# A transformer block on eight cores: weights laid out by the host, loads without waits, roundings moved up, a root on pointer scalars and products in PSUM

## The chip, the cores and the metric
The kernel runs on one Trainium2 chip, on all 8 cores, with no exchange between them: each core takes 8 of the 64 sequences (512 tokens) and has its own copy of all weights in its memory. The metric is the device time in microseconds of the slowest core, as the median of several executions. Everything below is about the slowest core of the profiled execution, core 7.

## The reference
For each sequence of 64 tokens with 288 channels, and one conditioning vector of 288:

```
ada = silu(cond) @ W_ada + b_ada                      # six pieces of 288
h   = layernorm(x) * (1 + scale_msa) + shift_msa
q, k, v = split(h @ W_qkv + b_qkv), 16 heads of 18
x   = x + gate_msa * (softmax(q k^T / sqrt(18)) v @ W_proj + b_proj)
h   = layernorm(x) * (1 + scale_mlp) + shift_mlp
x   = x + gate_mlp * (gelu(h @ W_fc1 + b_fc1) @ W_fc2 + b_fc2)      # 288 -> 1152 -> 288
```

All tensors are fp32. The layernorms have eps 1e-6 and no weights of their own.

## The kernel before, in words
**Tiles.** The 512 tokens of a core are 4 tiles of 128 (two sequences each), in two halves of two tiles. Channels lie in three blocks: 128, 128, and the remaining 32 repeated four times over the partitions ("rest").

**Split products.** The large products run in fp32r. Each weight and each activation is split into a rounded high part and a low part (the difference): ScalarE writes the high part (`split_hi`, L409; `t1_hi`, L432; `t2_hi`, L468), GpSimd or VectorE the low part (L356, L366, L549; `t1_lo`, L613; `t2_lo`, L707). A product then takes seven passes (`PASSES`, L54), the seventh for the rest block; fc2 takes three per chunk.

**First stage.** SyncE (`sp`) issues the loads in order: conditioning, first half of x, bias and first third of W_ada, the q/k part of W_qkv (rest copies, bias, two blocks), second half of x, the v part, the rest of W_ada, W_proj. TensorE transposes the conditioning vectors (L999), multiplies them with W_ada (L1018) and transposes the result (L1022); VectorE takes scales and shifts from PSUM (L759, L760). Meanwhile VectorE computes the row statistics of the first half, `statistics` (an inverse root by an integer seed and three Newton steps), normalises (L591, L592), and then computes the row sums of the second half (`sums(1)`, L755, which waits for the load) ahead of L759. TensorE transposes the normalised tiles (L830), VectorE modulates them (L604, L607), ScalarE rounds them (L432), with three weight roundings ahead of the first of these in its queue (L485), and q/k products begin (L859). The second half follows the same way.

**Attention.** The order on every engine is written out by hand (`q_and_k(1, n)` mixed with `scores`, `transpose_probs`, `weigh_values`, `transpose_outputs`, `project`; from L1033). Three PSUM banks (`ring`) are handed round in the order `RING_ORDER`; `claim` waits until the user three places before has been read (`released`, L191). Ahead of each group of scores, transposes and weighings TensorE runs a product on constants, `keep_warm` (L911), which computes nothing that is used. The conditioning's other four pieces are computed in `late_conditioning` (L904), copied by ScalarE (L416), stored to memory, and read back repeated over the partitions (L316) as `gate_a`, `mod_b`, `gate_b`.

**Second norm.** VectorE's order mixes softmax parts, `add_attention` (product with the gate L674, add L676), `ln2_sums`, `statistics` for tiles 0 and 1 one at a time (other work is put between the Newton steps through `between`), then `ln2` (L685, L690, L695). fc1's and fc2's weights share one staging area with W_qkv (`mlp_stage`), so their loads wait: fc1's on SyncE until the v subtraction is done (L319), fc2's on GpSimd's queue, each behind the subtraction of one fc1 block (L370). ScalarE's roundings of them are spread from L509 to L533.

**MLP.** TensorE: `up(0, ...)`, `down(0)`, transposes of tiles 2 and 3 (`transpose_second_norm`), `down(1)`, `up(1, ...)`, `down(2)`, `down(3)`. ScalarE applies gelu (L478) and rounds (L483); GpSimd subtracts for the first half (L387), VectorE for the second (L811). GpSimd computes x2 + gate * b_fc2 into `x_sb` (L379, L381); `add_mlp` multiplies by the gate (L720) and adds (L724); SyncE stores in halves of a tile (L334).

## Time and profile before
| what | value |
|---|---|
| median of 3 executions | 116.24 us (116.22 to 117.72) |
| the profiled execution | 117.12 us |
| its span on the slowest core (core 7) | 115.3 us (the other cores: 112.3 to 114.8) |
| busy in the span | TensorE 98.9 us (86%), VectorE 70.8 (61%), ScalarE 53.9 (47%), GpSimd 41.9 (36%) |
| moved by DMA | 10.53 MB in 6438 packets |

The span runs from the first to the last instruction of the core; 1.8 us of the profiled time lie around it. Names of engines in the rows: PE is TensorE's products, PEld its weight loads, DVE VectorE, ACT ScalarE, POOL GpSimd, SP SyncE; L with a number is the line of the kernel.

### The profile page before, as it was taken

The page shows a single profiled execution, that of the slowest core. Times are in us where ns is not written, and L with a number is a line of the kernel's source. Part 1 is how long each engine was busy: PE and PEld are TensorE (multiplying, and loading weights), DVE is VectorE, ACT ScalarE, POOL GpSimd, SP SyncE. Part 2 cuts the span into 40 slices and gives each one's busy share as a digit, 9 for nine tenths or more (in the row PEclk, how much of TensorE's full clock was granted, in tenths as well). Part 3 has the DMA queues.
Part 4 walks back from the last instruction along what each step waited for, and adds up shares of the span by engine and source line. Part 5 has one row for each costly group of instructions (what it writes and reads, how often), then busy time and mean ns, then how long its engine had stood idle before and what let it go on. Part 6 is the DMA issues. An engine that isn't in the chain of part 4 may idle for free.

```text
span 115.3 us, 2453 instructions; the slowest of 8 cores (112.3 to 115.3 us)
## 1 busy us (share of the span) xinstructions
PE 98.9 (86%) x965; PEld 82.3 (71%) x965; DVE 70.8 (61%) x199; ACT 53.9 (47%) x111; POOL 41.9 (36%) x43
## 2 busy tenths in 40 slices
PE   4944838999999999999977939999999499999970
PEld 2314607998768898976853928586999399999960
DVE  5685089876392343038999999365999953542320
ACT  5000719057929285692094447145992113992000
POOL 7930351900000009288658000605588990000000
PEclk9999678599999999999999997699999998888887
DMA  1989996698300378995250000000000011000001
GB/s 37 222 198 265 242 225 156 199 315 144 114 6 13 85 200 218 198 213 143 83 159 0 0 0 0 0 6 0 0 0 3 0 57 51 0 0 0 22 29 51
DMA packets 6438, 10.53 MB, mean 91 GB/s; under 512 B 750, under 2 KB 4281, under 8 KB 6428
## 3 DMA queue, kind: packets, MB, share of 16 engines
q1 hardware_dynamic: 5996, 8.91, 30.7%
q0 software_dynamic: 432, 1.48, 6.6%
q8 instruction: 7, 0.11, 0.4%
q14 instruction: 3, 0.02, 0.1%
HBM read 9.76 MB, written 0.63 MB: 90 GB/s over the span
## 4 chain that ended last, share of the span: by engine, by line
PE 57%; DVE 22%; DMA 8%; issue 5%; SPq 3%; ACT 2%; DVEq 0%
PE ring L859 13%; PE ring L988 10%; PE ring L885 9%; DMA x_sb<-in_x 8%; PE ring L972 5%; PE score L927 5%; PE pv L950 3%; DVE rstd L581 3%; PE ring L895 2%; DVE newton L577 2%; DVE x L676 2%; DVE newton L573 2%; DVE probs L626 2%; DVE stats L553 2%; PE score L830 2%
## 5 line engine op out<-in xcount | busy, mean ns | idle before, releaser
L366 POOL TENSOR_TENSOR wfc<-mlp_stage,wfc 128x864 fp32r<-128x864 f32 (+2 forms) x6 | 13.9, 2317 | 34.3 <-ACT wfc L409 34.1
L859 PE MATMUL ring<-tok,wqkv 128*128 128x256 f32 x112 | 16.4, 306 | 2.4 <-ACT tok L432 2.4
L859 PEld LDWEIGHTS ring<-tok,wqkv 128*128 128x128 f32 x112 | 15.3, 208 | 4.0 <-issue 3.4
L885 PE MATMUL ring<-tok,wfc 128*128 128x256 f32 x126 | 16.6, 294 | 0.1
L885 PEld LDWEIGHTS ring<-tok,wfc 128*128 128x128 f32 x126 | 16.0, 203 | 0.7 <-ACT g L478 0.4
L988 PE MATMUL ring<-wfc,g_hi 128*128 128x288 f32 x72 | 15.3, 308 | 0.0
L988 PEld LDWEIGHTS ring<-wfc,g_hi 128*128 128x128 f32 x72 | 12.3, 204 | 0.0
L478 ACT ACTIVATE g<-ring,bfc 128x256 f32<-128x256 f32 x18 | 8.4, 468 | 7.3 <-PE ring L885 7.0
L911 PE MATMUL score<-warm 128*128 128x512 bf16 x26 | 9.9, 492 | 1.5 <-DVE warm L726 1.5
L988 PE MATMUL ring<-wfc,g_lo 128*128 128x288 f32 x36 | 11.0, 307 | 0.0
L451 ACT ACTIVATE probs<-probs 128x512 f32<-128x512 f32 x8 | 5.0, 629 | 10.2 <-DVE probs L626 10.1
L927 PEld LDWEIGHTS score<-qkt 18*64 18x64 f32 x256 | 8.1, 133 | 2.0 <-issue 2.0
L927 PE MATMUL score<-qkt 18*64 18x64 f32 x256 | 9.2, 220 | 0.0
L972 PE MATMUL ring<-wproj,ot 126*128 126x288 f32 (+1 forms) x24 | 8.3, 472 | 0.9 <-ACT ot L464 0.9
L387 POOL TENSOR_TENSOR g_lo<-g,g_hi 128x256 fp32r<-128x256 f32 x9 | 6.6, 736 | 6.6 <-ACT g_hi L483 6.4
L356 POOL TENSOR_TENSOR wqkv<-mlp_stage,wqkv 128x576 fp32r<-128x576 f32 (+1 forms) x4 | 4.2, 1054 | 10.4 <-ACT wqkv L409 10.1
L483 ACT ACTIVATE g_hi<-g 128x256 fp32r<-128x256 f32 x18 | 7.5, 418 | 0.6
L436 ACT ACTIVATE qkt<-ring 128x512 f32<-128x512 f32 x8 | 4.7, 595 | 6.0 <-PE ring L859 6.0
L619 DVE TENSOR_REDUCE row_max<-score 128x8 f32<-128x512 f32 x8 | 5.5, 686 | 3.0 <-PE score L927 3.0
L988 PEld LDWEIGHTS ring<-wfc,g_lo 128*128 128x128 f32 x36 | 7.3, 203 | 0.0
L972 PEld LDWEIGHTS ring<-wproj,ot 126*128 126x128 f32 (+1 forms) x24 | 4.4, 212 | 3.5 <-issue 1.8
L626 DVE TENSOR_TENSOR probs<-score,row_max 128x512 f32<-128x512 f32 x8 | 5.5, 690 | 2.2 <-PE pt L937 1.9
(113 smaller groups left out, 171.5 us busy)
## 6 DMA issues: line engine op xcount, KB each, us to landing
mlp_stage<-in_L_cond_W_fc POOLq DMA_DIRECT2D x3, 432.0 KB, 3.8
mlp_stage<-in_L_cond_W_fc SPq DMA_DIRECT2D x2, 576.0 KB, 4.7
ada_space<-ada_scratch SPq DMA_DIRECT2D x4, 288.0 KB, 9.3
ada_space<-ada_scratch SPq DMA_DIRECT2D x2, 576.0 KB, 10.1
ada_space<-in_L_cond_W_ada SPq DMA_DIRECT2D x1, 972.0 KB, 11.7
ada_space<-in_L_cond_W_ada SPq DMA_DIRECT2D x1, 648.0 KB, 8.0
x_sb<-in_x SPq DMA_DIRECT2D x2, 288.0 KB, 6.3
mlp_stage<-in_L_cond_W_qkv SPq DMA_DIRECT2D x2, 288.0 KB, 8.0
```

Source lines behind the costliest of these rows:

```text
L366: pool.tensor_tensor(lo, raw, hi, ALU.subtract).then_inc(s_w_lo, 1)
L387: pool.tensor_tensor(g_lo[:, c, :], g32[:, c % 2, :], g_hi[:, c, :], ALU.subtract).then_inc(s_g_lo[0], 1)
L478: nc.scalar.activation(g32[:, c % 2, :], bank("fc1", g_, c)[:, 0:HT], ACT.Gelu_apprx_tanh, bias=bfc1[:, c:c + 1]).then_inc(s_gelu, 1)
L483: nc.scalar.activation(g_hi[:, c, :], g32[:, c % 2, :], ACT.Copy).then_inc(s_g_hi, 1)
L619: v.tensor_reduce(row_max[:, b, :], score[b][:, :].rearrange("p (n k) -> p n k", k=L), AXIS_X, ALU.max).then_inc(s_max, 1)
L626: v.tensor_tensor(probs[:, 4 * b:4 * b + 4, :].rearrange("p c (s k) -> p c s k", s=2), score[b][:, :].rearrange("p (c s k) -> p c s k", s= ...
L859: last = mm(to[:, which * HT:(which + 1) * HT], wqkv[:, of_w, cols(which * GROUPS + n)], tok[:, of_tok, half(g_)], start=k == 0, stop=k == ...
L885: last = mm(to[:, 0:HT], wfc1[:, of_w, cols(n)], tok[:, of_tok, half(g_)], start=k == 0, stop=k == len(PASSES) - 1)
L911: mm(place[:, :], warm[:, 0:P], warm[:, :], start=True, stop=True)
L927: last = mm(score[b][odd * L:(odd + 1) * L, at:at + L], qkt[rows, c, 0, seq], qkt[rows, c, 1, seq], start=True, stop=True)
L972: last = mm(to[:, 0:C], ot[0:rows, t % 2, n, :], wproj[0:rows, n, :], start=n == 0, stop=n == 2)
L988: last = mm(to[:, 0:C], a[:, c, cols(t % TH)], wfc2[:, w, c, :], start=c == 0 and a is g_hi and w == 0, stop=c == FC - 1 and a is g_lo)
```

## The change
The host lays every weight out as it will lie in SBUF (the rest block already repeated, biases in its rows, W_proj already ordered by heads), x and the output as partition by tile, and the conditioning vectors transposed and padded; each block is then one load of long rows. Staging for q/k and v and for fc1 is separate; fc2 takes over the q/k and v staging. All loads but fc2's are issued without a wait; fc2's wait on SyncE until the q/k and v subtractions are done, ahead of the stores of the late conditioning. The conditioning transposes on TensorE go, and silu is applied in place. ScalarE's roundings of fc1 and fc2 move up, from L509 to L533 into the stretch from the first `take_qk(1, 0)` to `exp(2, 0)`. The row sums of x's second half move behind `t1_lo(0, 2)`. The root handles each tile's column by itself, with tensor_scalar instructions that take their other factors as per-partition scalars. The products with the gates stay in PSUM. The fc2 bias goes in as a product of ones with the two-part bias. Ten of the keep-warm products go; the first warming is 24 in one piece. h has half its size, and down(1) runs ahead of the transposes of tiles 2 and 3.

```
-WARM_UP, WARM_UP_MORE, WARM_UP_LAST = 5, 10, 3
+WARM_UP, WARM_UP_LAST = 24, 3
...
             if kind == "fc2":
-                return s_fc2, (n[0] + 1) * len(PARTS)
+                return s_y, (n[0] + 1) * len(PARTS)
             if kind == "ada":
-                return s_ada_row, 4
+                return s_ada_row, 1
...
-            return {"v": s_v, "ot": s_ot, "pr": s_pr}[kind], n[0] + 1
+            return {"v": s_v, "ot": s_ot, "pr": s_x2}[kind], n[0] + 1
...
+            sp.dma_start(cond_t[0:KADA, :, :], cond).then_inc(s_cond, 16)
             load_x(0)
+            sp.dma_start(wada_first[KADA:KADA + 1, 2, :], b_ada[0:2 * C].unsqueeze(0)).then_inc(s_ada_first, 16)
+            sp.dma_start(wada_first[0:KADA, :, :], w_ada_first).then_inc(s_ada_first, 16)
+            for n in range(3):
+                sp.dma_start(qk_stage[:, n, :], w_qk[n]).then_inc(s_qk_ld[n], 16)
             load_x(1)
+            sp.dma_start(v_stage[:, :, :], w_v).then_inc(s_v_ld, 16)
+            sp.dma_start(wada_late[KADA:KADA + 1, 2, :], b_ada[2 * C:ADA].unsqueeze(0)).then_inc(s_ada_late, 16)
+            sp.dma_start(wada_late[0:KADA, :, :], w_ada_late).then_inc(s_ada_late, 16)
+            for n in range(3):
+                sp.dma_start(fc1_stage[:, n, :], w_fc1[n]).then_inc(s_fc1_ld[n], 16)
+            sp.dma_start(wproj[:, :, :], w_proj).then_inc(s_proj_ld, 16)
+            for n, chunks in enumerate(fc2_groups):
+                sp.wait_ge(s_w_lo, 2 if n < 2 else 4)
+                sp.wait_ge(s_qkv_lo, 1 if n < 2 else 2)
+                sp.dma_start(fc2_stage[n], w_fc2[:, chunks, :]).then_inc(s_fc2_ld[n], 16)
...
+            pool.memset(bfc2_row[:, :], 0.0).then_inc(s_zero, 1)
+            pool.memset(ones[:, :].bitcast(F32), 1.0).then_inc(s_zero, 1)
...
-            pool.dma_start(bfc1[:, :], b_fc1.rearrange("(c p) -> p c", p=P), allow_slow_non_contiguous=True).then_inc(s_bias, 16)
-            pool.dma_start(bfc2_row[:, :], b_fc2.unsqueeze(0).to_broadcast([P, C])).then_inc(s_bias, 16)
+            pool.dma_start(bfc1[:, :], b_fc1).then_inc(s_bias, 16)
+            pool.dma_start(bfc2_row[0:2, :], b_fc2.unsqueeze(0).to_broadcast([2, C])).then_inc(s_bias, 16)
...
-            nc.scalar.activation(cond_sb[:, :], cond_sb[:, :], ACT.Silu).then_inc(s_silu, 1)
-            act.wait_ge(s_cond_tr, 1)
+            nc.scalar.activation(cond_t[0:KADA, :, 0:B], cond_t[0:KADA, :, 0:B], ACT.Silu).then_inc(s_cond_t, 1)
...
             for n in range(GROUPS):
                 take_qk(0, n)
+            act.wait_ge(s_bias, 16 * 2)
+            nc.scalar.activation(bfc2[:, :], bfc2_row[:, :], ACT.Copy).then_inc(s_bfc2, 1)
...
             take_qk(1, 0)
+            split_hi(QKV_SPLIT, QKV_SPLIT + 1)
             take_pt(0, 0)
             take_qk(1, 1)
             exp(1, 0)
             take_pt(0, 1)
-            split_hi(QKV_SPLIT, QKV_SPLIT + 1)
+            split_hi(QKV_SPLIT + 1, QKV_SPLIT + 2)
             exp(1, 1)
             take_qk(1, 2)
             take_pt(1, 0)
+            split_hi(QKV_SPLIT + 2, FC1_SPLIT)
             take_qk(1, 3)
             take_pt(1, 1)
-            split_hi(QKV_SPLIT + 1, QKV_SPLIT + 2)
+            split_hi(FC1_SPLIT, FC1_SPLIT + 1)
             take_v(2)
             take_ot(0)
-            split_hi(QKV_SPLIT + 2, FC1_SPLIT)
+            split_hi(FC1_SPLIT + 1, FC1_SPLIT + 2)
             exp(2, 0)
+            split_hi(FC1_SPLIT + 2, ALL_SPLIT)
             exp(2, 1)
-            split_hi(FC1_SPLIT, FC1_SPLIT + 2)
...
+            def statistics(which, tiles, k, between=()):
+                def of_each(operation):
+                    nonlocal k
+                    for t in tiles:
+                        operation(t, slice(t, t + 1)).then_inc(step, 1)
+                    k += len(tiles)
+                    if between:
+                        between.pop(0)()
+                    dve.wait_ge(step, k)
...
+                of_each(lambda t, at: v.tensor_scalar(minus_half[:, at], var_eps[:, at], -0.5, None, ALU.mult))
+                for _ in range(NEWTON):
+                    of_each(lambda t, at: v.tensor_scalar(newton[:, at], rstd[:, at], rstd[:, at], minus_half[:, at], ALU.mult, ALU.mult))
+                    of_each(lambda t, at: v.tensor_scalar(rstd[:, at], newton[:, at], 1.5, rstd[:, at], ALU.add, ALU.mult))
...
             def add_attention(t):
-                v.tensor_tensor(u_tmp[:, t % 2, :], bank("pr", t)[:, 0:C], gate_a[:, t, :], ALU.mult).then_inc(s_pr, 1)
+                u = bank("pr", t)[:, 0:C]
+                v.tensor_tensor(u, u, gate_a[:, t, :], ALU.mult).then_inc(s_pr, 1)
                 dve.wait_ge(s_pr, t + 1)
-                v.tensor_tensor(x2[:, t, :], x_sb[:, t, :], u_tmp[:, t % 2, :], ALU.add).then_inc(s_x2, 1)
+                v.tensor_tensor(x2[:, t, :], x_sb[:, t, :], u, ALU.add).then_inc(s_x2, 1)
...
             def add_mlp(t):
-                u = u_tmp[:, t % 2, :]
+                u = bank("fc2", t)
                 for part in PARTS:
-                    v.tensor_tensor(u[:, part], bank("fc2", t)[:, part], gate_b[:, t, part], ALU.mult).then_inc(s_fc2, 1)
-                dve.wait_ge(s_x3, t + 1)
+                    v.tensor_tensor(u[:, part], u[:, part], gate_b[:, t, part], ALU.mult).then_inc(s_fc2, 1)
...
             normalise(1)
-            sums(1)
...
             t1_lo(0, 2)
-            statistics(0, TH, TH, steps, [lambda: rest_lo(QK_SPLIT, v_raw, v_place), fill_ones])
+            sums(1)
+            statistics(0, range(TH, NT), steps, [lambda: rest_lo(QKV_SPLIT - 1, v_raw, v_place), fill_ones])
...
-                keep_warm(score[b], KEEP_WARM)
+                if p >= TH:
+                    keep_warm(score[b], KEEP_WARM)
...
             def down(t):
                 to = claim("fc2", t)
+                if t == 0:
+                    pe.wait_ge(s_bfc2, 2)
+                mm(to[:, 0:C], ones[:, :], bfc2[:, :], start=True, stop=False)
...
             down(0)
+            down(1)
             transpose_second_norm(2)
             transpose_second_norm(3)
-            down(1)
             up(1, 0, FC)
```

`transpose_probs` and `weigh_values` have the same condition on their keep-warm product. ScalarE copies the late conditioning with one instruction instead of four, the "plus one" coming from a per-partition bias. GpSimd's `add_fc2_bias` is gone.

## Rows read from the trace of the kernel before

**Rows 1.** Stretches, core 7: us, busy time of each engine, granted clock, DMA share, GB/s
```profile
core 7: us, PE busy (x) PEld busy (x) DVE busy (x) ACT busy (x) POOL busy (x), PEclk, DMA share, GB/s
38.90:51.80 12.90, 12.90 (x194) 11.27 (x192) 4.02 (x11) 9.36 (x15) 5.78 (x3) 1.00 0.91 201
51.80:61.20 9.40, 8.02 (x123) 5.85 (x121) 8.62 (x15) 4.24 (x7) 6.46 (x6) 1.00 0.41 119
69.00:75.90 6.90, 6.80 (x58) 5.03 (x58) 3.99 (x17) 3.54 (x6) 2.00 (x1) 0.75 0.00 0
```

**Rows 2.** The chain in order of time, its beginning: start us, us, what
```profile
5.21 9.54 DMA x_sb<-in_x
```

**Rows 3.** Timeline 0 to 27 us: start, us, engine line op names, waits in brackets
```profile
4.04 3.06 PE L911 MATMUL score<-warm 128*128 128x512 bf16 x10
...
10.21 1.51 PE L1018 MATMUL pv<-ada_space,cond_t 96*32 96x128 f32 x36 [3.11 <-DMA ada_space<-in_L_cond_W_ada]
...
12.09 0.62 PE L1022 MATMUL pt<-ident,probs_t 128*128 128x128 f32 x2 [0.37 <-ACT probs_t L403]
12.09 1.82 ACT L409 ACTIVATE wqkv<-mlp_stage 128x576 fp32r<-128x576 f32 x3
...
15.51 0.16 DVE L759 TENSOR_SCALAR mod_t<-pt 128x16 f32<-128x16 f32 x1
...
16.84 0.42 ACT L432 ACTIVATE tok<-probs 128x256 fp32r<-128x256 f32 x1 [2.92 <-DVE probs L607]
...
25.18 0.37 DVE L592 TENSOR_SCALAR h<-x_sb,moments,rstd 128x96 f32<-128x96 f32 x1
...
26.42 0.60 PE L830 MATMUL ring<-ident,h 128*128 128x128 f32 x4
```

**Rows 4.** Stretches of 1 us, columns as in rows 1: DMA share and GB/s at the end
```profile
8.00:9.00 1.00, 0.00 (x0) 0.00 (x0) 0.83 (x6) 0.00 (x0) 0.00 (x0) 1.00 1.05 226
23.00:24.00 1.00, 1.00 (x11) 1.00 (x10) 0.83 (x6) 0.84 (x2) 0.24 (x1) 1.00 1.05 403
```

**Rows 5.** The chain, keep-warm products in it, first and last of ten
```profile
29.56 0.23 PE score L911
...
49.16 0.21 PE pv L911
```

**Rows 6.** Timeline 52 to 76 us
```profile
54.22 1.94 DVE L676 TENSOR_TENSOR x<-x_sb,u_tmp 128x288 f32<-128x288 f32 x1
...
59.05 4.16 POOL L366 TENSOR_TENSOR wfc<-mlp_stage,wfc 128x864 fp32r<-128x864 f32 x2 [2.13 <-ACT wfc L409]
...
59.34 1.73 DVE L577 SCALAR_TENSOR_TENSOR newton<-newton,var_eps 128x1 f32<-128x1 f32 x1
...
61.59 1.63 DVE L581 SCALAR_TENSOR_TENSOR rstd<-newton,rstd 128x1 f32<-128x1 f32 x1
...
64.65 0.16 DVE L581 SCALAR_TENSOR_TENSOR rstd<-newton,rstd 128x1 f32<-128x1 f32 x1
...
65.42 0.46 DVE L674 TENSOR_TENSOR u_tmp<-ring,ada_space 128x288 f32<-128x288 f32 x1
...
65.91 0.46 DVE L676 TENSOR_TENSOR x<-x_sb,u_tmp 128x288 f32<-128x288 f32 x1
...
68.45 0.39 DVE L660 TENSOR_TENSOR o_sb<-pv,rden 64x36 f32<-64x36 f32 x2
...
75.89 2.08 PE L885 MATMUL ring<-tok,wfc 128*128 128x256 f32 x14
```

**Rows 7.** Timeline 91 to 92 us
```profile
91.27 0.52 PE L830 MATMUL score<-ident,h 128*128 128x128 f32 x3 [1.61 <-DVE h L695]
...
91.71 0.60 ACT L468 ACTIVATE tok<-score 128x512 fp32r<-128x512 f32 x1 [4.59 <-PE score L830]
```

**Rows 8.** The chain at 92 us, products of down(1)
```profile
91.78 3.60 PE ring L988 x27
```

**Rows 9.** DMA issues: what, count, KB each, median us from issue to landing
```profile
ada_space<-ada_scratch SPq DMA_DIRECT2D x4, 288.0 KB, 9.3
...
bfc_row<-in_L_cond_b_fc POOLq DMA_DIRECT2D x1, 144.0 KB, 7.7
```

More of the change, by code:

```diff
@@ L10 @@
 from contextlib import ExitStack
-from itertools import islice
 import concourse.bass as bass
@@ L234, in v_raw @@
         def v_raw(rows, n):
[L235 removed]
+            return v_stage[rows, n, :]
         def v_place(rows, k):
@@ L263, in _ @@
         def _(sp):
-            w_ada_v = w_ada.rearrange("(k p) n -> p k n", k=3)
-            def load_ada(part, done):
-                sp.dma_start(wada[0:KADA, :, part], w_ada_v[:, :, part]).then_inc(done, 16)
-            def load_rest(place, w, done):
-                for r in range(REP):
-                    sp.dma_start(place[r * REM:(r + 1) * REM], w[2 * P:C, :]).then_inc(done, 16)
             def load_x(g_):
                 tiles = slice(g_ * TH, (g_ + 1) * TH)
-                sp.dma_start(x_sb[:, tiles, :], x_t[tiles].rearrange("t p c -> p t c")).then_inc(s_x[g_], 16)
@@ L291, in _ @@
-            load_qkv(slice(0, 2 * C), s_qk_ld)
-            load_x(1)
-            load_qkv(slice(2 * C, 3 * C), s_v_ld)
-            load_ada(slice(2 * C, 3 * C), s_wada[1])
-            load_ada(slice(3 * C, ADA), s_wada[2])
-            by_parity = w_proj.rearrange("(j two d) n -> two j d n", two=2, d=D)
-            for which in range(2):
-                sp.dma_start(wproj[0:WIDE, which, :], by_parity[which, 0:7]).then_inc(s_proj_ld, 16)
-            sp.wait_ge(s_proj_zero, 1)
-            for which in range(2):
-                sp.dma_start(wproj[which * GAP:which * GAP + D, 2, :], by_parity[which, 7]).then_inc(s_proj_ld, 16)
@@ L333, in _ @@
                     sp.wait_ge(s_y, t * len(PARTS) + n + 1)
-                    sp.dma_start(out_t[t][:, part], x2[:, t, part]).then_inc(s_out, 16)
+                    sp.dma_start(out[:, t, part], x_sb[:, t, part]).then_inc(s_out, 16)
             sp.wait_ge(s_out, 16 * NT * len(PARTS))
@@ L413, in ada_rows @@
                 act.wait_ge(ready["ada"], 1)
-                for j in range(4):
-                    rows = slice(j * GAP, j * GAP + B)
-                    nc.scalar.activation(ada_sb[rows, :], bank("ada")[rows, 0:C], ACT.Identity,
-                                         bias=1.0 if j == 2 else 0.0).then_inc(s_ada_row, 1)
+                act.wait_ge(s_plus, 4)
+                nc.scalar.activation(ada_sb[0:3 * GAP + B, :], bank("ada")[0:3 * GAP + B, 0:C], ACT.Identity,
+                                     bias=plus_one[0:3 * GAP + B, :]).then_inc(s_ada_row, 1)
             def modulate_rest():
@@ L751, in _ @@
             sums(0)
-            steps = statistics(0, 0, TH, 0)
+            steps = statistics(0, range(TH), 0)
             normalise(0)
             normalise(1)
-            sums(1)
             dve.wait_ge(s_mod_tr, 1)
@@ L801, in _ @@
             ln2_sums(3)
-            statistics(1, TH, TH, steps)
+            statistics(1, range(TH, NT), steps)
             ln2(2)
@@ L987, in down @@
                     for a, w in ((g_hi, 0), (g_hi, 1), (g_lo, 0)):
-                        last = mm(to[:, 0:C], a[:, c, cols(t % TH)], wfc2[:, w, c, :], start=c == 0 and a is g_hi and w == 0,
+                        last = mm(to[:, 0:C], a[:, c, cols(t % TH)], wfc2[:, w, c, :], start=False,
                                   stop=c == FC - 1 and a is g_lo)
```

255 lines of the change are left out of this document (112 added, 143 removed).

## The prediction, made before the changed kernel was run

> **What bounds the kernel now.** I read the stretch view first, then the chain of waits, then the timeline where the chain changes hands. From 38.9 to 51.8 us TensorE is busy for all 12.90 us at full clock [rows 1], and the chain there is TensorE alone, as it is back to 18.8 and again in the MLP. Elsewhere it is not. In the beginning the chain runs through the load of the second half of x, 9.54 us from issue to landing [rows 2]: VectorE sits in that wait, and the scales of the first norm, transposed into PSUM by 12.71, are first touched at 15.51, so the first token rounding starts at 16.84 [rows 3] and the first q/k product behind it. From 51.8 to 61.2 TensorE has 8.02 busy us of 9.40 and VectorE 8.62 [rows 1]; the chain is VectorE's, and several of its small instructions are ten times too long [rows 6]. In the MLP TensorE stands 1.61 us for the second norm's last tile [rows 7]. All times are core 7's, the slowest. This execution took 117.12 us, 1.8 more than its span of 115.3; the median is 116.24, 0.88 less, and what I find comes off both.
>
> **Start.** The first modulation weights hold TensorE until 10.21 [rows 3]. Their queue place stays (997 KB up to their end, 974 now), so I leave that. The conditioning transposes go; 24 warming products replace 15, of which ten took 3.06 us [rows 3]: from 1.46 on they end between 8 and 9.5, ahead of 10.2. The scales are transposed at 12.71 as now. VectorE, no longer held by x's second half ("late row sums"), takes them 2.8 us earlier and has the first block modulated by 14.1. Next in line is ScalarE: ahead of the first token rounding its queue has three weight roundings, which ended at 13.91, 0.61 us each [rows 3], when the last q/k block had come. The last of the new three has 96 KB more ahead of it, 0.4 us at the 226 GB/s that the queue moved then [rows 4]. So 14.3 instead of 16.84: 2.6 us. SP's queue shrinks from 30 load issues to 18, but the DMA share was 1.05 at 8 us [rows 4]: the engines were full, and earlier issue alone brings nothing. Bounds of the rate: 226 GB/s in one stretch, 403 with fc1's 4.6 KB rows in another [rows 4]; at the second, modulation weights and q/k blocks would both be 2 us earlier; at 200 GB/s, as slow below the first as I can argue, 1 us later. I take the first, being that of the same stretch with all cores loading.
> The moved sums cost VectorE 0.8 us later, and the root has ten steps of two one-column instructions instead of twelve of one (0.27 for 0.2: 0.4 more). The second half's normalisation ended at 25.55 and TensorE came for it at 26.42 [rows 3]: 0.9 of cover for 1.2. I charge 0.2 (0 to 0.6). Start: 2.4 us.
>
> **Keep-warm products.** Ten go (scores, transposed probabilities, weighing; tiles 0 and 1). Each has 0.21 to 0.32 us of the chain for itself, first at 29.56, last at 49.16 [rows 5]; 2.5 together. What is late next is ScalarE: before 52 us it gets three more weight roundings, 0.9 to 1.2 us each by their columns, and loses three small copies of the conditioning rows. Its queue laid against TensorE's, the tightest are the second tile's probabilities, copied 0.5 us before they are weighed, and the first outputs, 0.7 before the projection. I take 2.3 (1.0 to 2.5).
> Waits are added. ScalarE waits for both MLP biases before it rounds one. The load of that row, now of two partitions instead of 128, landed 7.7 us after issue [rows 9]; issued at 20, it comes between 22 and 28, and ScalarE at 24.6. Behind it are the Exp table, both v copies and the second half's token rounding; the v bank is wanted 4 us after its copy's old end, so a stall of 3 fits. VectorE's subtraction for the low bias part (0.5 us) is on nobody's path. On SP the stores and spreads of the conditioning rows now stand behind the fc2 loads and their waits for weight subtractions (done by 20). All 7.5 MB at 226 GB/s are through by 35; two us for the stores and 9.3 for a spread [rows 9] make 47; the gate is wanted at 48.7 by the new clock.
>
> **Second norm, 51.8 to 75.9.** GpSimd's weight subtractions follow the roundings: six of at least 2.1 us (two took 4.16, [rows 6]), started 5 us earlier and no longer waiting for loads, over by about 55 of this stage's clock. In the old trace they lie over VectorE's chain: the add of tile 0 takes 1.94 us instead of 0.46, root steps 1.73 and 1.63 instead of 0.16, the last ending at 63.2 with GpSimd's pair [rows 6]. That is 4.6 us, part of it waited for anyway. Laid out again: that add ends at 54.7; the last tile's scores bind VectorE until 59.7; maximum and subtraction 1.4, seven small steps 1.4: 62.5. Add, sums and tile 2's outputs end at 65.8, against 68.84 [rows 6]. Norms and the last outputs, 5.2: 71.0. TensorE transposes them, 0.75, and starts fc1 at 71.8 instead of 75.89 [rows 6]: 4.1 us. If the clock there is 0.75 again [rows 1], transposes, weighing and projection take 0.9 more: 3.2. I take 3.8.
> The skill speaks to two edits here. By the Trainium skill (SBUF — State Buffer, Who interferes with whom) a VectorE instruction with two SBUF inputs blocks on a GpSimd instruction that reads SBUF, and one with a single SBUF input outside the two-port modes does not; with the first half the long rows agree [rows 6], the second no row of before shows, and by it the root on pointer scalars keeps 0.16 a step whatever GpSimd does. By the Trainium skill (VectorE: DVE Perf Modes, The TRN2 errata) a PSUM source costs 62 cycles more than an SBUF one, 65 ns on each of about five adds on the path, by estimate 0.3 us lost. Here the product from PSUM and the undisturbed add from SBUF both took 0.46 [rows 6]; the measurement decides. Products written to PSUM have no row: between nothing and, as for an output elsewhere, 0.05 each; I charge nothing.
>
> **MLP.** Out go the wait of 1.61 [rows 7] and GpSimd's eight bias instructions, which were beside the path. As down(1) now comes before the transposes, nothing covers the rounding after them: 0.60 on ScalarE [rows 7], and after two pairs of products 0.2 more for the low part: 0.85. The bias product adds four matmuls of 0.133 (27 took 3.60, [rows 8]): 0.54. 1.61 - 0.85 - 0.54 = 0.2. Releasing fc2's bank after the add costs at most 0.1. The third and fourth root lies behind down(0) and down(1), 7 us of cover: should pointer scalars not dodge GpSimd at all, the rival that the change doesn't do what it says, it would still cost nothing, 107.5.
> The rest I cost at nothing: h at half size waits only for transposes long done, the projection weights come 30 us early, the new memsets end by 8 us, before the modulation weights; without that cover they would cost under 1 us.
>
> **Sum.** 2.4 + 2.3 + 3.8 + 0.2 = 8.7. 117.12 - 8.7 = 108.4 for the profiled execution; 116.24 - 8.7 = 107.5.
>
> **Rivals.** A: contiguous loads land faster. For it the 403 GB/s [rows 4], against it that few loads were queued then. Start 4.4 instead of 2.4: 105.5. B: the covers are too thin: last q/k block 0.6 later, normalisation 0.6, 1.0 of ScalarE's stall coming through, low clock in the norm 0.6; 2.8 back, 110.3. C: everything queued at once makes x and the modulation weights 4 us later: start -1.6, keep-warm 2.3, norm 0.8, MLP 0.2, 1.7 in all: 114.5, no change. Against it, the queue was full already. D, slower: the clock. Without warming products from 29 to 50 us TensorE falls to 1.2 GHz. It has full clock there now and 0.75 in the mean where VectorE holds it up [rows 1]. Twenty us of TensorE work remain; 13 of them at half clock add 13 us: 120.5. Slower by over 2% begins at 11. Against it, TensorE has no gaps in that stretch.
>
> **Numbers.** Forecast 0.61 (105.8 to 109.5), A 0.14, B 0.18, C 0.04, D 0.03. The range takes in A and B with their spread, 104.2 to 111.2. About 2% is what a measurement of this kernel tells from no change: faster 0.93, same 0.04, slower 0.03.
>
> **What would show it.** Right: scales taken within 0.2 us of their transposition; first token rounding near 14.3; VectorE's sums finding x landed; no warming product from 27 to 47; ScalarE's wait for the bias under 3 us with TensorE not waiting; adds under 0.5 us and one-column root steps under 0.2; GpSimd idle in the second norm; fc1 starting 8.5 us earlier; a gap of TensorE of 0.8 after the last norm's transposes. Wrong: modulation weights after 11 us, TensorE waiting for ScalarE's copies between 30 and 48, granted clock under 1 there, long root steps beside GpSimd.

## The result, and the profile after

The changed kernel takes 107.69 us (median of 4, 107.27 to 118.98), the kernel before 116.91 in the same session. The ratio is 0.920 (95% interval 0.909 to 0.930): faster; 107.5 were forecast. (Between these medians lie 9.2 us and not the 8.7 forecast, as the kernel before is 0.67 slower here than the 116.24 that the forecast starts from.) The profiled execution took 107.27 us with a span of 105.5 on core 2 (the others 103.6 to 105.5). In some executions one core or several run at a lower clock and the whole takes some per cent more; the medians include these executions, the ratios leave them out.

One core's end says little here: cores with a stretch at a low clock end later. So I compare medians over the eight cores. Each column is worked out from every core's timeline (median of the eight differences; the first column is the median moment of the first q/k product, the last that of the end of TensorE's last product).

| us, median of 8 cores | first q/k product at | q/k to first score | scores, all | last score to fc1 | fc1 to last product | last product at |
|---|---|---|---|---|---|---|
| before | 16.74 | 12.18 | 30.59 | 16.06 | 34.09 | 110.24 |
| changed | 14.46 | 13.70 | 27.64 | 11.65 | 33.79 | 101.60 |

So 8.6 us: the first scores come only 0.3 us sooner, the stretch of scores gives 2.7 between the medians of its ends (28.70 to 28.38, 59.29 to 56.27), the stage to fc1 4.8, the MLP 0.8 (differences of the medians of each moment; two cores of before have a mean granted clock of 0.82 from the second half's fc1 to the end, which takes them 1.7 us longer, and the usual core gives 34.09 - 33.79 = 0.3). The total was forecast as 8.7, but by 2.4, 2.3, 3.8 and 0.2.

Stretches of core 2 after; columns us, busy time by engine, granted clock, DMA share and GB/s, against [rows 1].

```profile
core 2: us, PE busy (x) PEld busy (x) DVE busy (x) ACT busy (x) POOL busy (x), PEclk, DMA share, GB/s
25.60:29.30 3.70, 3.67 (x16) 3.39 (x18) 1.93 (x6) 2.47 (x5) 0.00 (x0) 0.54 0.73 237
29.30:48.85 19.55, 19.30 (x334) 17.46 (x335) 8.77 (x20) 14.65 (x25) 9.43 (x4) 1.00 0.56 110
48.85:68.40 19.55, 18.25 (x231) 13.77 (x235) 16.42 (x51) 9.44 (x17) 4.56 (x3) 1.00 0.09 20
...
58.00:69.00 11.00, 9.86 (x112) 7.74 (x115) 10.08 (x38) 5.75 (x11) 0.00 (x0) 1.00 0.01 1
...
85.50:89.00 3.50, 2.69 (x21) 2.15 (x19) 2.16 (x6) 1.12 (x3) 0.00 (x0) 1.00 0.02 5
```

From 29.3 to 48.9 TensorE is busy 19.30 of 19.55 us at full clock without the ten warming products. But in the first row the 14 products of the values run at a mean granted clock of 0.54, close to the lower of the two levels, 1.2 and 2.4 GHz. That is so on four of the eight cores (3.16 to 3.65 us for these products); on the other four they take 2.12.

The timeline of the start, core 2 after, against [rows 3]: start us, us, engine line op names, wait in brackets.

```profile
9.50 1.51 PE L967 MATMUL pv<-ada_space,cond_t 96*32 96x128 f32 x36 [0.82 <-DMA ada_space<-in_w_ada_first]
...
11.38 1.83 ACT L352 ACTIVATE wqkv<-qk_stage 128x576 fp32r<-128x576 f32 x3
...
11.95 0.17 DVE L705 TENSOR_SCALAR mod_t<-pt 128x16 f32<-128x16 f32 x1 [1.64 <-PE pt L971]
...
12.13 2.78 POOL L324 TENSOR_TENSOR wqkv<-qk_stage,wqkv 128x576 fp32r<-128x576 f32 x2 [4.97 <-ACT wqkv L352]
...
12.88 0.85 DVE L549 TENSOR_TENSOR probs<-probs,mod_t 128x256 f32<-128x256 f32 x1
...
13.76 0.42 ACT L374 ACTIVATE tok<-probs 128x256 fp32r<-128x256 f32 x1 [0.56 <-DVE probs L549]
...
14.21 0.98 DVE L555 TENSOR_TENSOR tok<-probs,tok 128x256 fp32r<-128x256 f32 x1
...
14.44 1.31 PE L809 MATMUL ring<-tok,wqkv 128*128 128x256 f32 x6 [1.08 <-ACT tok L374]
...
17.80 0.82 DVE L498 BATCH_NORM_STATS2 stats<-x_sb 128x6 f32<-128x288 f32 x2
...
20.85 0.45 DVE L522 TENSOR_SCALAR newton<-rstd,minus_half 128x1 f32<-128x1 f32 x2
21.33 0.34 DVE L523 TENSOR_SCALAR rstd<-newton,rstd 128x1 f32<-128x1 f32 x2
...
24.27 0.30 PE L780 MATMUL ring<-ident,h 128*128 128x128 f32 x1 [1.18 <-DVE h L534]
...
25.63 3.65 PE L845 MATMUL ring<-wqkv,tok 128*128 128x288 f32 x14
```

The same step on two SBUF arrays and the same products of the values, core 7 before:

```profile
16.38 0.42 DVE L607 TENSOR_TENSOR probs<-probs,mod_t 128x256 f32<-128x256 f32 x1
...
27.46 2.10 PE L895 MATMUL ring<-wqkv,tok 128*128 128x288 f32 x14
```

The scales are taken as they are transposed (11.95), x has landed before its sums (17.80, no wait), and the first token rounding is at 13.76. The gain is lost behind it: with GpSimd's subtractions under way, VectorE's steps on two SBUF arrays take 0.85 and 0.98 (L549, L555) instead of the 0.42 of core 7 before (the seven other cores of before have one or two such steps too, 0.56 to 1.27 each); the root's pairs of instructions, one for each tile, take 0.45 and 0.34; TensorE waits 1.18 us for the second half, and then does the values at the low clock, 3.65 us instead of 2.10.

The second norm, core 2 after, against [rows 6]:

```profile
58.88 0.28 DVE L522 TENSOR_SCALAR newton<-rstd,minus_half 128x1 f32<-128x1 f32 x1
59.20 0.21 DVE L523 TENSOR_SCALAR rstd<-newton,rstd 128x1 f32<-128x1 f32 x1
...
60.00 0.47 DVE L615 TENSOR_TENSOR ring<-ring,ada_space 128x288 f32<-128x288 f32 x1
60.50 0.45 DVE L617 TENSOR_TENSOR x<-x_sb,ring 128x288 f32<-128x288 f32 x1
...
68.42 0.83 PE L835 MATMUL ring<-tok,wfc 128*128 128x256 f32 x5
```

No step is long any more and fc1 starts at 68.42 instead of 75.89. GpSimd has nothing to do from 58 to 69 us (the row of that stretch above). Two edits are the first to be asked, and the experiments must say which it was: the roundings are earlier, and the forms of VectorE's instructions are new (a root on pointer scalars, that is, factors read one per partition, and products left in PSUM).

### The profile page after: what moved, and what is told of

It reads as the page before. It is cut to its first block, busy times and chain, and to the rows that moved or that the text cites. A ratio compares the mean times of both kernels' runs of the same rounds, so it can differ in the third digit from the quotient of the medians.

```text
span 105.5 us, 2447 instructions; the slowest of 8 cores (103.6 to 105.5 us)
## 1 busy us (share of the span) xinstructions
PE 93.7 (89%) x960; PEld 78.5 (74%) x965; DVE 65.5 (62%) x223; ACT 52.7 (50%) x108; POOL 32.7 (31%) x33
## 4 chain that ended last, share of the span: by engine, by line
PE 61%; DVE 23%; DMA 7%; issue 4%; ACT 1%; SPq 1%; DVEq 0%
PE ring L944 14%; PE ring L835 13%; PE score L878 8%; DMA ada_space<-in_w_ada_first 7%; PE ring L809 7%; PE ring L845 4%; PE ring L925 3%; PE pt L889 3%; DVE newton L522 3%; DVE tok L555 2%; DVE rstd L523 2%; PE pv L903 2%; PE ring L854 1%; PE pv L967 1%; DVE wqkv L494 1%
## 5 line engine op out<-in xcount | busy, mean ns | idle before, releaser
L809 PE MATMUL ring<-tok,wqkv 128*128 128x256 f32 x112 | 15.3, 286 | 2.0 <-ACT tok L374 1.4
L835 PE MATMUL ring<-tok,wfc 128*128 128x256 f32 x126 | 15.8, 283 | 0.8 <-ACT tok L410 0.7
L809 PEld LDWEIGHTS ring<-tok,wqkv 128*128 128x128 f32 x112 | 13.6, 188 | 3.8 <-issue 2.0
L835 PEld LDWEIGHTS ring<-tok,wfc 128*128 128x128 f32 x126 | 14.9, 189 | 1.7 <-issue 1.3
L944 PE MATMUL ring<-wfc,g_hi 128*128 128x288 f32 x72 | 14.4, 295 | 0.0
L333 POOL TENSOR_TENSOR wfc<-fc_stage,wfc 128x1152 fp32r<-128x1152 f32 (+1 forms) x3 | 7.9, 2648 | 19.6 <-ACT wfc L352 19.6
L944 PEld LDWEIGHTS ring<-wfc,g_hi 128*128 128x128 f32 x72 | 11.5, 188 | 0.0
L861 PE MATMUL score<-warm 128*128 128x512 bf16 x29 | 9.0, 457 | 1.5 <-DVE warm L668 1.5
L861 PEld LDWEIGHTS score<-warm 128*128 128x128 bf16 x31 | 3.4, 114 | 6.0 <-issue 2.5
L761 DVE TENSOR_TENSOR g_lo<-g,g_hi 128x256 fp32r<-128x256 f32 x9 | 3.8, 426 | 3.9 <-ACT g_hi L425 3.9
## 6 DMA issues: line engine op xcount, KB each, us to landing
qk_stage<-in_w_fc SPq DMA_DIRECT2D x2, 432.0 KB, 13.2
```

The costliest lines, as they stand in the source:

```text
L333: pool.tensor_tensor(lo, raw, hi, ALU.subtract).then_inc(s_w_lo, 1)
L809: last = mm(to[:, which * HT:(which + 1) * HT], wqkv[:, of_w, cols(which * GROUPS + n)], tok[:, of_tok, half(g_)], start=k == 0, stop=k == ...
L835: last = mm(to[:, 0:HT], wfc1[:, of_w, cols(n)], tok[:, of_tok, half(g_)], start=k == 0, stop=k == len(PASSES) - 1)
L861: mm(place[:, :], warm[:, 0:P], warm[:, :], start=True, stop=True)
L944: last = mm(to[:, 0:C], a[:, c, cols(t % TH)], wfc2[:, w, c, :], start=False, stop=c == FC - 1 and a is g_lo)
```

## The experiments

The ratios are to the kernel before on the same chip. "The stage" is the time from the last score to fc1. The table of stages is continued at the end of this section.

**The changed kernel again, and the sums moved back.** The first run is the changed kernel as it is.

> The changed kernel itself, as the yardstick for the runs beside it on this chip: 107.7 us, 8.0% (6.7 to 9.4) under the kernel before. What is asked of its profile is the half clock over the values' product of the first norm (14 products in 3.65 us at a granted clock of 0.54 on core 2): if it belongs to the kernel, an episode of one to three microseconds below 0.8 lies somewhere in 14 to 30 us on nearly every core again, and the values end near 29.3; if it was a chance of one execution, they end near 27.8 and the time is near 106.

Ratio 0.928 (0.911 to 0.945), median 108.14. Cores 1 and 2 kept full clock all along and began the scores at 26.63 and 27.09, 13.18 and 13.24 us after their first q/k product; the other six, each below full clock in the mean between q/k and scores (0.87 to 0.98), at 27.73 to 28.87. But only on three of these six (3, 5 and 6) does the low clock lie over the values, which then take 3.36 to 3.63 us instead of 2.12 and make the stretch 14.26 to 14.66. On the other three it costs nothing (13.22 to 13.26): their scores are late because their q/k products were (14.48 to 15.61), and the low clock lies where TensorE would have waited for VectorE anyway (core 0 waits 0.39 us for the second half, core 1 1.59). So the episode over the values comes again, though not on nearly every core as I had asked, and costs up to about 1.5 us. Nothing that I ran says what brings it: a wait of TensorE stands ahead of it, but cores 1 and 2 have that wait too (1.59 and 1.18 us).

```
+            sums(1)
             dve.wait_ge(s_mod_tr, 1)
...
-            sums(1)
             statistics(0, range(TH, NT), steps, ...
```

> The second half's row sums and square sums go back to where the kernel before had them, ahead of the modulation's offsets, so that VectorE stands before them until the token block has landed (13.1 us); nothing else differs from the changed kernel. The term of the prediction says that the start loses what it gained: 2.4 us, so 110.1. What the trace after suggests instead is that VectorE was short of work time more than of order in this start: from 11.4 to 13.1 it would stand idle, and its work beyond comes later by these 1.2 to 1.7 us, of which the keys and values see about 1.2, so 108.9. If the order is worth nothing, because the values are late for another reason (the half clock, the second half's norm), 107.7.

Ratio 0.932 (0.921 to 0.942), median 108.05 (107.55 to 108.86): within a few tenths of its yardstick, 108.14 on the same chip (ratio 0.928). My term (2.4) and my revised one (1.2) both fall; of the three, no effect fits best. The timeline of its core 1:

```profile
14.72 0.82 DVE L498 BATCH_NORM_STATS2 stats<-x_sb 128x6 f32<-128x288 f32 x2 [4.52 <-DMA x_sb<-in_x]
...
17.47 0.94 PE L809 MATMUL ring<-tok,wqkv 128*128 128x256 f32 x6 [2.60 <-ACT tok L374]
18.75 7.48 PE L809 MATMUL ring<-tok,wqkv 128*128 128x256 f32 x50 [0.34 <-ACT tok L374]
...
26.92 0.44 PE L780 MATMUL ring<-ident,h 128*128 128x128 f32 x2 [0.25 <-ACT qkt L378]
27.12 2.10 PE L845 MATMUL ring<-wqkv,tok 128*128 128x288 f32 x14
29.15 1.03 PE L878 MATMUL score<-qkt 18*64 18x64 f32 x30
```

VectorE does stand for x, and the first q/k product is 2 us later than in the changed kernel (median 16.41 for 14.46). But from there to the scores it takes 11.52 instead of 13.70 (medians): fewer gaps between its products, and the low clock falls into them (0.85 or 0.86 in the mean on every core). The first scores: 27.90 against 28.38, and 28.24 in the run before. Starting the q/k products sooner moved waiting behind them.

**Which edit shortened the second norm?** Late roundings first, ScalarE's order being that of the kernel before:

```
             take_qk(1, 0)
-            split_hi(QKV_SPLIT, QKV_SPLIT + 1)
...
+            split_hi(FC1_SPLIT, FC1_SPLIT + 2)
             take_pt(2, 0)
...
```

> The roundings of fc1's and fc2's weights on ScalarE go back to their places in the kernel before, and the square root on pointer scalars and the products in PSUM stay. Theory one, that the stage of the second norm became 4.3 us shorter because the weights are rounded before it and GpSimd is idle in it: 3 to 4 us lost, 110.7 to 111.7, and the stage from the last score product to fc1's first is near 23 us long. Theory two, that it became shorter by forms that GpSimd doesn't hold up: under 1 us lost, at most 108.7, with the one-column steps and the additions still under 0.5 us beside GpSimd's work.

Median 109.43 (106.55 to 115.28), too scattered for a ratio; the profiled execution at 106.55 is no slower. The stage is 11.65 us on every core, as in the changed kernel. By my expectation this speaks for theory two. But GpSimd's pair for fc2 now lies from 53.96 to 58.13 on the profiled core, over only the first three steps of the root (0.27, 0.21 and 0.27), so it tries the new forms for about 1 us and no more.

Then the root and the attention's product of the kernel before:

```
-                    of_each(lambda t, at: v.tensor_scalar(newton[:, at], rstd[:, at], rstd[:, at], minus_half[:, at], ...
+                    of_all(lambda: v.tensor_tensor(newton[:, ts], rstd[:, ts], rstd[:, ts], ALU.mult))
...
-                u = bank("pr", t)[:, 0:C]
+                u = u_tmp[:, t % 2, :]
...
```

> The square root goes back to the kernel before's two-column steps with two arrays as inputs, and the attention's gated product back to an SBUF buffer, so the following addition reads two SBUF inputs; the early roundings stay. Theory one (the roundings do it): GpSimd is idle in the second norm, so these forms meet nothing there; 107.2 to 107.7, perhaps 0.5 us less, as seven steps of two columns take 0.16 us each where the pairs take 0.21 to 0.46 each in the first norm. Theory two (the forms do it): 3 us or more lost, 110.7 or above. Should the root of the first half be held up by GpSimd's work beside it (1.59 us for one step in the kernel before), up to 1 us is lost at the start in both.

Ratio 0.920 (0.912 to 0.929), median 106.77 (106.52 to 107.25): about 1 us better than the changed kernel by the end of the last product (100.22 for 101.25; the ratios' intervals overlap), and the stage is 11.41. That speaks for theory one. So neither edit is needed while the other stands. The new forms even cost: the second half's root in the first norm, core 7 here, against 0.45 and 0.34 above:

```profile
20.68 0.16 DVE L530 TENSOR_TENSOR newton<-rstd 128x2 f32<-128x2 f32 x1
20.88 0.16 DVE L531 SCALAR_TENSOR_TENSOR newton<-newton,var_eps 128x2 f32<-128x2 f32 x1
21.07 0.16 DVE L532 SCALAR_TENSOR_TENSOR rstd<-newton,rstd 128x2 f32<-128x2 f32 x1
```

A round is 0.59 us for both tiles instead of 0.86, three rounds 0.8. The four cores that kept full clock take 11.83 to 12.03 us from q/k to the scores, where those of the changed kernel took 13.18 and 13.24: 1.2 us. The first score is at 26.52 (median) instead of 28.38; the rest goes with the low clock, which costs at most 0.6 us here.

Both of these edits together:

> Late roundings and old forms together, everything else as in the changed kernel. Each alone cost nothing (107.0 and 106.8 us), and in the run with late roundings GpSimd's share of fc2's rounding ended at 58.1 us, just where the second norm's root begins, against 63.2 in the kernel before, where the blocks had also to be fetched by GpSimd's own queue after each rounding. Theory one, loads decide: fc1's and fc2's blocks are in SBUF ahead of time, so even the late roundings end before the second norm, and both old edits together cost nothing: 106.5 to 107.5, the stage from the last score product to fc1 11.4 to 11.7 us. Theory two, either of the two edits is enough and both undone bring the collision back: 3 to 4 us lost, 110.5, the stage 15.5 us as in the kernel before.

Ratio 0.921 (0.910 to 0.931), median 110.04 (107.09 to 115.48), the stage 12.59 (0.9 over its twin with new forms, the run with late roundings), the last product at 101.22. Nearly theory one: one step of 1.33 us is all that is left of the collision, as GpSimd's pair ends at 58.9.

```profile
54.77 4.16 POOL L333 TENSOR_TENSOR wfc<-qk_stage,wfc 128x864 fp32r<-128x864 f32 x2 [3.20 <-ACT wfc L352]
...
57.62 1.33 DVE L529 TENSOR_TENSOR newton<-rstd 128x1 f32<-128x1 f32 x1
58.98 0.16 DVE L530 SCALAR_TENSOR_TENSOR newton<-newton,var_eps 128x1 f32<-128x1 f32 x1
```

With both edits undone the collision is still mostly gone. Two things of the change remain there. The blocks lie in SBUF in time and GpSimd fetches none of them itself: its pair starts 2.9 us ahead of the root's first Newton step here (54.77 and 57.62) and 0.4 behind it in the kernel before (59.05 in [rows 6] and 58.66 in the line below). And the last tile's maxima and subtractions now go between the root's first steps, ahead of the Newton steps, where the kernel before had them between the Newton steps; no run puts that back. That it is the loads is thus argued and not shown. Core 7 before:

```profile
58.66 0.16 DVE L573 TENSOR_TENSOR newton<-rstd 128x1 f32<-128x1 f32 x1
```

**The collision on purpose, with new and with old forms.** The edit common to both (fc1's roundings are late as well, as two runs ago):

```
             take_ot(1)
+            split_hi(FC1_SPLIT, FC1_SPLIT + 1)
             exp(3, 0)
             exp(3, 1)
+            split_hi(FC1_SPLIT + 1, FC1_SPLIT + 2)
...
```

> fc2's first two roundings are put on ScalarE behind the outputs of tile 1 and behind the last exponential, so that GpSimd's part of them (2 x 2.1 us) lies from about 57.5 to 62, over the second norm's root and additions, as it lay in the kernel before; root on pointer scalars and products in PSUM as in the changed kernel. ScalarE delays the last exponentials by 0.86 us. If pointer scalars and PSUM operands are what makes VectorE indifferent to GpSimd: the one-column steps stay at 0.14 to 0.28 us beside it, the stage from the last score product to fc1 stays near 12, the time at most 108.5. If GpSimd holds these up as well: 3 us or more lost, 111.

> The same placing of fc2's roundings, with the old root (two inputs from SBUF) and the attention's product in SBUF: the kernel before's collision in the changed kernel. If the collision was the 3.8 us of the second norm: steps of 1.6 us and more beside GpSimd, the stage 14.5 to 16 us, the time 110 to 111.5, so 2.5 to 4 over its twin with new forms. If the stage was long in the kernel before for another reason (the fetching of fc2's blocks, order on TensorE): within 0.7 us of its twin.

New forms: the stage stays 11.65 on all eight cores; its times are too scattered for a ratio (median 110.07, 107.38 to 119.03), the last product at 101.07 (median). Old forms: ratio 0.958 (0.946 to 0.970), median 111.99, the stage 17.17 (15.72 to 17.61; I had expected 14.5 to 16), the last product at 106.04. Core 1 with new forms:

```profile
56.02 2.01 POOL L333 TENSOR_TENSOR wfc<-qk_stage,wfc 128x864 fp32r<-128x864 f32 x1 [5.28 <-ACT wfc L352]
...
56.97 0.27 DVE L522 TENSOR_SCALAR newton<-rstd,minus_half 128x1 f32<-128x1 f32 x1
57.28 0.21 DVE L523 TENSOR_SCALAR rstd<-newton,rstd 128x1 f32<-128x1 f32 x1
...
59.14 0.45 DVE L617 TENSOR_TENSOR x<-x_sb,ring 128x288 f32<-128x288 f32 x1
```

and core 1 with old forms:

```profile
57.76 1.26 DVE L530 TENSOR_TENSOR newton<-rstd 128x1 f32<-128x1 f32 x1
...
59.40 2.03 POOL L333 TENSOR_TENSOR wfc<-qk_stage,wfc 128x864 fp32r<-128x864 f32 x1 [0.40 <-ACT wfc L352]
...
59.44 2.00 DVE L530 TENSOR_TENSOR newton<-rstd 128x1 f32<-128x1 f32 x1
61.48 0.16 DVE L531 SCALAR_TENSOR_TENSOR newton<-newton,var_eps 128x1 f32<-128x1 f32 x1
...
65.23 0.30 PE L926 MATMUL ring<-ident,o_sb 128*128 128x128 f32 x1 [3.17 <-DVE o_sb L611]
```

A step with two SBUF inputs that starts beside GpSimd's ends with it (59.44 + 2.00 = 61.44 and 59.40 + 2.03 = 61.43); one with pointer scalars passes. By the Trainium skill (SBUF — State Buffer, Who interferes with whom) a VectorE instruction with two SBUF inputs contends with a GpSimd instruction that reads SBUF, and one with at most one SBUF input outside the 2-port modes does not. This twin agrees: 2.00 us against 0.27. The two long steps (1.26 and 2.00 for 0.16 each) are the same on all eight cores and make 2.9 us. Core 1's stage is 15.73, 4.1 over its twin's, so 1.2 are left there; the median core has 5.5 over, so 2.6. The rest lies behind the steps: TensorE waits 3.17 us for VectorE, stands half of the time, and then gets a lower clock. In the mean of the stage that is 0.89 on the two cores with 15.7 us and 0.77 to 0.80 on the six with 16.8 to 17.6.

```profile
60.00:64.00 4.00, 2.06 (x16) 1.59 (x14) 3.69 (x10) 1.91 (x4) 1.43 (x1) 1.00 0.00 0
64.00:68.00 4.00, 2.77 (x42) 2.46 (x43) 3.71 (x21) 1.95 (x4) 0.00 (x0) 0.87 0.00 0
68.00:73.00 5.00, 4.90 (x23) 3.23 (x22) 2.95 (x9) 2.10 (x5) 2.01 (x1) 0.76 0.00 0
```

**The warming products.** All ten back:

```
-                if p >= TH:
-                    keep_warm(score[b], KEEP_WARM)
+                keep_warm(score[b], KEEP_WARM)
...
```

> The ten products that keep TensorE warm in the first half of the attention return (L885, L903, L913 of the kernel before). They lie in a stretch with TensorE busy 19.25 of 19.50 us at a granted clock of 1.00, so each costs its 0.21 to 0.23 us in full: +2.3, 109.8 to 110.2, and the stretch from the first to the last score product 30.2 to 30.6 us long against 27.5 to 28.2. Theory two, their cover is free because TensorE waits less for ScalarE and VectorE behind them: under 1 us, at most 108.6. Theory three, they hold the clock and their removal cost something elsewhere: no loss or a gain.

The stretch of all scores is 29.90 instead of 27.64 (29.89 to 29.97 on the eight cores): 2.3 us more, the cost that I expected, though the stretch itself is shorter than the 30.2 to 30.6 that I had written down. Ratio 0.936 (0.924 to 0.948), median 110.11.

**The host's layout, one load of it.**

```
-"w_ada_first": ada[:, :, 0:2 * C], "w_ada_late": ada[:, :, 2 * C:ADA]
+"w_ada_first": ada, "w_ada_late": ada
...
+            sp.dma_start(wada_first[0:KADA, :, :], w_ada_first[:, :, 0:2 * C])...
```

> The changed kernel, but the modulation's weights come as one array again and the two loads take columns out of it, 2,304 bytes and 4,608 bytes in a row, as in the kernel before (in the changed kernel each load reads its own array, whole rows). Theory one, the host's layout makes the loads faster: the first modulation product starts 0.5 to 1 us later than at 9.5 (median of the cores; 9.95 in the kernel before), and the q/k products with it, time 0.3 to 1 us up, 108.2. Theory two (rival A of the prediction turned round, the layout is nothing to this load, the bytes and the queue's order are): first product at 9.3 to 9.6, time 107.5.

The first modulation product is at 10.15 (median), against 9.53 and 9.05 in the two runs of the changed kernel and 9.95 before: with rows of 6.9 KB instead of pieces of 2.3 it is 0.6 to 1.1 us sooner. The three other runs on this chip, all with long rows, have 9.46 to 9.66: 0.5 to 0.7. Median 116.17 (108.56 to 119.68), ratio 0.932 (0.925 to 0.940), which can't be told from the changed kernel's; the last product is at 102.06 (101.25 and 101.60).

**Gaps filled, a bank freed sooner, both.** All three on the kernel with old forms.

```
-WARM_UP, WARM_UP_LAST = 24, 3
+WARM_UP, WARM_UP_LAST = 26, 6
```

> On the kernel with the old forms (e3_forms_old, 106.8 us): two more warming products ahead of the modulation and three more ahead of the first q/k products, in places where TensorE waits 0.9 and 1.07 us anyway. Theory: the stretch at half clock in 14 to 29 us, which half of the cores show (1.2 to 1.5 us longer there: first score at 26.7 against 25.8), follows on TensorE's waits; filled, fewer cores have it, the median first score at 26.0 and the slowest core about 1 us sooner, 105.8. Rival: the clock falls at moments that have nothing to do with these waits, or the products run over into the work behind them: 106.8 or up to 0.5 more.

Inconclusive: ratio 0.914 (0.905 to 0.922), median 107.45. Five of eight cores keep full clock up to the scores instead of four, which is no difference to speak of, one of the five then has 0.94 in the scores, which take it 30.66 us, and the median first score is no sooner (27.09 for 26.52).

```
-                u = bank("fc2", t)
+                u = u_tmp[:, t % 2, :]
...
-                return s_y, (n[0] + 1) * len(PARTS)
+                return s_fc2, (n[0] + 1) * len(PARTS)
```

> On the same kernel: the MLP's gated product goes to an SBUF buffer again, so its PSUM bank is free after the product (0.52 us earlier than after the addition), for which fc1's third chunk of the second half waits. GpSimd is idle there. Theory: the stretch from that half's first fc1 product to the end is 0.5 us shorter than 15.45, time 106.3. Rival: the wait is for something else (the rounding of the tokens, the Gelu before it) and 15.45 stays.

From the second half's first fc1 product to the end it takes 15.08 instead of 15.45: 0.4 us. Ratio 0.912 (0.906 to 0.918), median 106.26 (105.83 to 106.70).

> Both edits on the kernel with the old forms: 0.5 us by the bank and up to 1 us by the filled waits, 105.3 to 106.3, that is 1.2 to 2.2 us under the changed kernel; if neither holds, 106.8, which is still 0.7 under it.

Ratio 0.912 (0.906 to 0.917), median 106.21 (105.89 to 107.43, six executions): 0.05 under the run before it. Six cores keep full clock up to the scores here, four in the run before; the time doesn't show it. The filled gaps add nothing; the version to keep is the changed kernel with the old root and the attention's and the MLP's products in SBUF (e10): 106.26 against 107.69, 0.912 of the kernel before against 0.920, though the intervals overlap; the medians of the last product say the same, 99.70 against 101.25 and 101.60.

| us, median of 8 cores | q/k at | q/k to score | scores | to fc1 | last product at |
|---|---|---|---|---|---|
| changed, again | 13.98 | 13.26 | 27.59 | 11.65 | 101.25 |
| e1 sums early | 16.41 | 11.52 | 28.12 | 11.65 | 101.67 |
| e2 roundings late | 14.46 | 13.23 | 27.61 | 11.65 | 100.81 |
| e3 old forms | 14.18 | 12.07 | 28.28 | 11.41 | 100.22 |
| e4 both | 14.30 | 13.03 | 27.54 | 12.59 | 101.22 |
| e8a collision, new | 14.28 | 13.59 | 27.55 | 11.65 | 101.07 |
| e8b collision, old | 14.33 | 12.41 | 28.29 | 17.17 | 106.04 |
| e5 warming back | 14.41 | 13.49 | 29.90 | 11.65 | 103.14 |
| e9 sliced load | 15.09 | 13.26 | 27.85 | 11.65 | 102.06 |
| e6 gaps | 14.53 | 12.16 | 27.79 | 11.41 | 100.34 |
| e10 bank | 14.57 | 12.04 | 28.20 | 11.41 | 99.70 |
| e11 both | 14.60 | 12.08 | 28.00 | 11.41 | 100.06 |

## Why the prediction came out, step by step

**Start, forecast 2.4, measured 0.3: wrong.** Its first half held: scales taken at once, token rounding at 13.76 (14.3 forecast; the modulation weights were 0.4 to 0.7 us earlier, which I had left out), q/k 2.3 us sooner. The step that failed is "TensorE came for it at 26.42: 0.9 of cover for 1.2. I charge 0.2". The chain to the scores is VectorE's once the q/k products start early. On core 2 it takes the scales 3.56 us sooner than core 7 did before (11.95 for 15.51), but has the second half normalised only 0.8 sooner (24.73 for 25.55): 2.7 us came in between, where I had 1.2. By the medians of the eight cores it is 2.6 sooner (14.57 to 11.98) and 0.5 sooner (the last normalising step begins at 24.31 for 24.83): 2.1. The sums are 0.8 of it, as forecast. On core 2 another 1.0 are two-input steps beside GpSimd's subtractions (0.85 and 0.98 for 0.42 each), for which I had no term. Core 7 of before was the one core without such a step, so over all cores this is less. The rest is a wait for a rounding of ScalarE and the root.

I priced the root at 0.27 for each of ten pairs, 2.7 us; undisturbed it takes 3.6 (5.43 to 9.01 us, first half), as the Newton pairs are 0.45 and 0.34. In the second half it takes 3.94 from its first step to the normalisation, the old form undisturbed 2.74 (core 2 of each kernel on the same chip): 1.2 more and not 0.4, the 1.2 that the old forms gave back. Against the kernel before only about 0.4 of that shows, because there GpSimd held up two of the old root's steps on every core (0.37 to 0.50 and 0.70 to 0.72 for 0.17): that this is the number I had is luck.

Cores at full clock show the loss without any low clock: from q/k to the scores 11.7 us before (cores 3 and 5) and 13.2 in the changed kernel, 1.5 of the 2.3 gained. The low clock over the values, 1.5 us on core 2 and on half of the cores, took most of the rest; I had no such episode in the forecast, though the start of before had its own (0.86 on five cores between q/k and scores).

**Warming products, forecast 2.3: right.** 2.3 us when put back, 2.7 for the stretch; what made the other 0.4 no run asked. The granted clock over the scores is 1.00 on six cores and 0.98 and 0.99 on the two others, so rival D has nothing for it. ScalarE waited 1.15 us for the bias row, of the 3 allowed, and TensorE did not.

**Second norm, forecast 3.8: size right, reason half right.** On core 7, the core of the forecast, fc1 now starts 11.64 us after the last score; it was 15.57, so 3.9. Five cores of before took 16.05 to 17.12 with a mean granted clock of 0.68 to 0.80 there, where after has 1.00 on all; that makes the median's gain 4.4 to 4.8. I gave it to GpSimd's work being over before the stage, and in the changed kernel it is (0.00 us from 58 to 69). But the earlier roundings that I named as the reason are not needed for it: with them the old forms cost nothing, without them the new forms cost nothing, and without both only 0.9 us come back, by the argument above because the blocks are there in time. And with the collision forced the whole 5.5 us hang on the forms. The estimate of 65 ns for a PSUM source did not show (0.45 for the add against 0.46 with both inputs in SBUF); that products written to PSUM cost nothing held (0.47 against 0.46). The root steps that I wanted under 0.2 take 0.28 and 0.21.

**MLP, forecast 0.2: right on the usual core**, where it is 0.3; the clock of two cores of before makes 0.8 of it in the medians. Reordering down(1) brought the second half's first fc1 product 1.0 us nearer to fc2's first product on weights (9.76 to 8.75), and the gap after the transposes is 0.67 of the 0.85 worked out. Behind it the changed kernel needs 15.45 to 15.54 instead of 14.74: two bias products, 0.13 each, and the wait for the bank, costed at "at most 0.1"; it is 0.4 (the run with the bank freed sooner).

**Rivals.** A in part: the layout brings 0.5 to 1.1 us, by one run, of the 2 that it supposed. B's place was right for the normalisation and its cover (its low clock was to come in the second norm and came in the first, and its stall of ScalarE didn't come), and its price of 2.8 is near the start's 2.1, but 1.0 more came in from the second norm, 0.4 from the scores and 0.6 from the MLP. So the sum agrees because errors of both signs cancelled; the terms are what to judge. C and D are excluded: the modulation weights came no later (first product at 9.53, 9.95 before), x landed at 13.1 us on core 2 and at 15.7 on the latest, ahead of its sums on every core, and the clock held over the scores.

## What to carry to other kernels

An edit that removes a wait brings only what the second chain allows: before you book the gain, add up the other engine's work to the next meeting point, with every instruction's price beside what now runs next to it. Two edits against one collision don't add; undo each alone and both, then force the collision, or the wrong one gets the credit, and what the unneeded one costs (1.2 us from q/k to the scores here) goes unseen. Where cores differ by clock, compare medians of all cores by stage, not the slowest core's end.

## What the runs showed of the hardware

A tensor_scalar on one column with two per-partition scalars took 0.27, with one 0.21, with immediates 0.14, and a form that reads two arrays, on one or two columns, 0.16; GpSimd beside them changed the last to 1.26 and 2.00 and, on one column, none of the others. On two columns a tensor_scalar with immediates is held up too: 1.59 us for 0.17 in the kernel before, until GpSimd's memset ends (6.93 and 6.90), where the changed kernel's one-column pair passes beside the same memset, and 0.67 in the run with old forms, until GpSimd's subtraction ends (19.83 and 19.80). So one column per instruction is a part of what the new root does, beside its pointer scalars. Core 7 before, core 2 after, and core 7 of the run with old forms:

```profile
4.78 2.12 POOL L349 MEMSET v<- 128x2432 f32 x1
...
5.34 1.59 DVE L565 TENSOR_SCALAR var_eps<-moments 128x2 f32<-128x2 f32 x1
```

```profile
5.04 2.12 POOL L317 MEMSET v<- 128x2432 f32 x1
...
5.43 0.21 DVE L516 TENSOR_SCALAR var_eps<-moments 128x1 f32<-128x1 f32 x2
```

```profile
17.99 1.81 POOL L324 TENSOR_TENSOR wqkv<-v_stage,wqkv 128x288 fp32r<-128x288 f32 x2 [3.32 <-ACT wqkv L352]
...
19.16 0.67 DVE L526 TENSOR_SCALAR var_eps<-moments 128x2 f32<-128x2 f32 x1
```

Cores of one kernel in one execution differ by a stretch at the low clock worth up to about 1.5 us, where it falls on work that TensorE would otherwise do at full clock; where it falls on a stretch that ends in a wait, it cost nothing. Five and six of eight cores were without it in the two runs with TensorE's waits filled, four in each of their two twins: too few to tell, and no gain in time.
